# One attention step of an AdaLN block: a maximum unit placed before the second half context on TensorE

## The diff under test

The first maximum unit of a step moves from behind half context 1 to ahead of it. In step 7 of each chunk (`s % NT == NT - 1`) it stays where it was. Nothing is added or removed, and the other engines' instructions are as before.

```diff
                 if s + 1 < ALL_STEPS:
                     scores(s + 1, 2)
                     scores(s + 1, 3)
+                if first is not None and s % NT < NT - 1:
+                    max_scores(first)
                 add_ctx(s, 1)
-                if first is not None:
+                if first is not None and s % NT == NT - 1:
                     max_scores(first)
                 if s + 2 < ALL_STEPS:
                     scores(s + 2, 0)
```

## What the kernel has to compute

```python
h = _layernorm(x, axis=-1) * (1 + ca) + sa
x = x + ga * _L0_attn_ref(h, Wq, Wk, Wv, Wo)      # 16 heads, softmax(q k^T / sqrt(8)) v
h = _layernorm(x, axis=-1) * (1 + cb) + sb
x = x + gb * _L0_ffn_ref(h, ...)                  # top 2 of 8 experts for each token
```

## The kernel as it stood

| | us |
|---|---|
| median of 3 runs | 979.07 |
| the profiled execution | 981.34 |
| its span, first to last instruction | 979.5 |
| TensorE busy with matmuls | 867.4 (89%) |
| TensorE weight loads | 397.8 (41%) |
| VectorE busy | 777.6 (79%) |
| ScalarE busy | 760.2 (78%) |
| GpSimd busy | 370.4 (38%) |

### One profiled run, no edit

How to read it: one execution, slowest core, us unless ns; L and a number is a source line. 1 busy time by engine, 2 the same in 40 slices (tenths; PEclk the granted TensorE clock), 3 DMA queues, 4 the chain that set the end, 5 groups by cost and what they waited for, 6 DMA issues and landing times. The chain is left out here.

```text
span 979.5 us, 22096 instructions
## 1 busy us (share of the span) xinstructions
PE 867.4 (89%) x7998; PEld 397.8 (41%) x7998; DVE 777.6 (79%) x1051; ACT 760.2 (78%) x1636; POOL 370.4 (38%) x659
## 2 busy tenths in 40 slices
PE   6655999999999999999999999999999869998991
PEld 3330233333333233323323333332332269998991
DVE  7879799999998978998898899989886126643386
ACT  6640699999999888899988889998888847666660
POOL 8720710000003541350245126024512616477573
PEclk8775699999999999999999999999999979999996
DMA  5762034142330010170100011110000112122553
GB/s 140 270 243 99 2 148 178 35 148 90 110 129 34 2 34 3 51 226 30 34 3 33 2 37 44 34 34 2 2 2 5 42 50 65 53 69 80 145 144 90
DMA packets 60396, 72.07 MB, mean 74 GB/s; under 512 B 9950, under 2 KB 42213, under 8 KB 60289
## 3 DMA queue, kind: packets, MB, share of 16 engines
q1 hardware_dynamic: 55456, 61.82, 19.2%
q0 software_dynamic: 4544, 8.44, 2.6%
q10 hardware_dynamic: 288, 0.40, 0.1%
HBM read 30.08 MB, written 41.06 MB: 73 GB/s over the span
## 5 line engine op out<-in xcount | busy, mean ns | idle before, releaser
L928 DVE TENSOR_REDUCE half_max<-ps_max 128x2 f32<-128x1024 f32 x512 | 596.7, 1217 | 61.5 <-PE ps_max L737 60.3
L858 ACT ACTIVATE probs<-ps_scores 128x512 f32<-128x512 f32 x1024 | 553.8, 596 | 72.7 <-PE ps_scores L758 58.1
L773 PE MATMUL ps_ctx<-probs,v_grp 128*32 128x256 f32 x4096 | 329.2, 393 | 13.2 <-ACT probs L858 12.3
L737 PE MATMUL ps_max<-k_set,q_set 48*128 48x512 bf16 x1024 | 207.5, 400 | 35.2 <-DVE half_max L928 29.4
L758 PE MATMUL ps_scores<-q_set,k_set 51*128 51x512 bf16 x1024 | 206.5, 386 | 1.0 <-DMA q_set<-max_rows 0.8
L773 PEld LDWEIGHTS ps_ctx<-probs,v_grp 128*32 128x32 f32 x4096 | 80.9, 108 | 141.2 <-issue 71.9
L758 PEld LDWEIGHTS ps_scores<-q_set,k_set 51*128 51x128 bf16 x1024 | 73.1, 93 | 134.7 <-ACT probs L858 94.6
L737 PEld LDWEIGHTS ps_max<-k_set,q_set 48*128 48x128 bf16 x1024 | 49.8, 94 | 190.5 <-DVE half_max L928 105.9
L1586 ACT ACTIVATE hid<-ps_up,w_tile 128x128 f32<-128x128 f32 x312 | 89.2, 368 | 47.9 <-PE ps_up L1753 47.1
L1554 POOL DMA_INDIRECT y_rows<-y,slots_in x78 | 91.0, 1166 | 64.0 <-DVE y L1623 47.5
L663 POOL CAST max_parts<-row_max 128x16 bf16<-128x16 f32 x32 | 6.3, 196 | 278.3 <-DVE row_max L936 278.0
(11 more groups left out here) (204 smaller groups left out, 643.9 us busy)
## 6 DMA issues: line engine op xcount, KB each, us to landing
slots<-zero_rows SPq DMA_DIRECT2D x43, 387.0 KB, 4.7
q_terms<-parts SPq DMA_DIRECT2D x24, 256.0 KB, 3.1
k_terms<-parts SPq DMA_DIRECT2D x24, 256.0 KB, 3.2
q_set<-q_terms SPq DMA_DIRECT2D x32, 192.0 KB
k_set<-k_terms SPq DMA_DIRECT2D x32, 192.0 KB
slots_in<-slots SPq DMA_DIRECT2D x78, 64.5 KB, 1.9
rows<-y_rows SPq DMA_DIRECT2D x16, 256.0 KB, 4.8
q_set<-max_rows SPq DMA_DIRECT2D x128, 3.0 KB
```

The lines of the kernel that those rows point to most:

```text
L737: ins = pe.matmul(ps_max[n % 2][:, r * BANK:(r + 1) * BANK], q_set[g % SETS][rows, u, tile * P:(tile + 1) * P], k_set[g % SETS][rows, u, c ...
L773: ins = pe.matmul(ps_ctx[32 * head:32 * head + 32, columns], v_grp[g % 2][:, tile, head, :], probs[:, s % RING, head, columns], start=tile ...
L858: act.activation(probs[:, s % RING, place, :], ps_scores[n % BANKS_S][:], ACT.Exp, scale=float(HD) ** -0.5).then_inc(slot_taken, 1)
L928: dve.reduce_max(half_max[tile // HT % 2][:, c, 2 * u:2 * u + 2, tile % HT], ps_max[n % 2][:].rearrange("p (r n) -> p r n", r=2), axis=AX. ...
```

## Timing with the edit

Faster: a run takes 1.2% less time than it did.

The changed kernel took 967.6 us (median of 4 runs, 964.77 to 970.23) against 979.48 for the kernel before (4 runs), a ratio of 0.988 with an interval of 0.984 to 0.992. A second comparison of five rounds gave 967.4 against 978.91, a ratio of 0.986 (0.984 to 0.988). The forecast of 965.6 is a ratio of 0.986.

A forecast was written before the change was run, and what follows sets the result against it. TensorE's order, 2.22 us a step, was taken as the floor, with badly spaced hand-overs to VectorE costing waits above it. Chunk gains summed to 13.5 us, 979.07 to 965.6; range 962 to 973, the forecast's own 963.5 to 968.

The forecast's parts named there:

- the joints: TensorE's hand-overs in a step: unit behind scores 0.22 us, half context behind unit 0.31, scores behind half context 0.57.
- Rival 3: TensorE: the move opens a hidden weight load, 0.10 us more in each of 210 steps, 986.6 us; chance 0.08.
- Rival 2: ScalarE takes over, steps of 2.22 us in a row can't be held, time stays at 979 us; chance 0.07.
- Rival 4: TensorE isn't a bound at all; all VectorE waits but the half-clock start open to gain, 925.4 us; chance 0.03.
- The plain chunk: Chunk with no routing beside it: 19.73 us falls to 19.32, by 0.19 in step 2, 0.19 in 5, 0.04 in 6.
- The rules of the working: Plain chunk's step times from joint costs, units 0.05 us after their buffer's reduction ends, reductions 1.14 apart, extras in some steps.
- the waits of steps 3 and 7: Plain chunk: these waits of 0.14 us go but give nothing, since ScalarE ends those stretches at the same time.
- Chunks 10, 13 and 11: Chunks with routing: 10 and 13 gain 0.70 us each as VectorE's run starts earlier; 11 gains 0.88, waiting less for GpSimd.
- Rival 1: VectorE-bound chunks give nothing, as the first unit's wait holds back scores and exponentials there; 971.1 us; chance 0.12.
- The sum: Gains of all chunks with units in their steps added together, 13.5 us; last two chunks and mix phase move forward unchanged.
- Chunk 0: First attention chunk, beginning at half clock with no VectorE wait: gain of 0.23 us.
- Chunk 15: Chunk where scores wait for the row maxima's DMA: everything before it moves by some 0.33 us, gain 0.33.

The follow-up runs named there:

- half reductions: Old and new order, each with reductions over half of each unit's columns and a tenth of the exponentials' scale; 939.87 us old order, 940.73 us new order.
- all steps: Changed kernel with the first unit ahead of half context 1 in all eight steps, step 7 too; 975.0 us.

## Afterwards

### Why the prediction was right, and where it was off

**What bounds the kernel, and the joints.** Right. The moved joints cost what the rows of the same kinds said, 0.23 for a unit behind scores and 0.31 for half context 1 behind the unit, the one that no row had shown. The half reductions confirm that the order is free on TensorE. Rival 3 is out by these joints. Rival 2 is out too, as steps of 2.22 stand in a row, but ScalarE was only 0.09 us a step away. Rival 4 is out by the plain chunk's 19.30 with short reductions.

One reading of the prediction was wrong without harm. It gave half context 1 only 0.3 us of room before the third exponential of the same step. By the kernel that exponential, for step s + 2, waits for the half context 1 of step s - 1. The one that waits for step s comes a step later, so the room was some 2.5 us. Only the copy in step 7 stands close behind half context 1.

**The plain chunk.** Forecast 19.32, measured 19.30, with steps 1, 2, 5 and 6 at 2.22. The rules of the working gave each step: 2.22, 2.38, 2.52 and 2.22 for steps 2 to 5 against 2.22, 2.38, 2.50, 2.22. That the waits of steps 3 and 7 would give nothing, as ScalarE ends those stretches, was right as well.

**Chunks 10, 13 and 11.** Forecast gains of 0.70, 0.70 and 0.88; measured 0.67, 0.67 and 0.86 to 0.89. VectorE's unbroken run was not shortened, it began earlier: with the move in step 1 alone chunk 13 has all of its gain and chunk 10 0.53 of 0.67. Rival 1 is out.

**The sum.** Without chunks 0 and 15 it had 12.94 us, and 12.98 was measured.

**The two misses are terms of the sum.** Chunk 0 was put at 0.23 and gave 1.7 to 2.1, since I took the clock's rise as given and left it to chance in the range. The 0.23 itself was right for the steps at full clock (0.24); the rest is the earlier rise, which depends on the order of step 0 and on when that step begins. Chunk 15 was put at a gain of 0.33 and lost 0.32 in one pair of profiles and 0.36 in the other, both smaller than what the chunk varies by from profile to profile. The step that failed there is "everything before it moves": SyncE's queue moved by 9.27 us and the chunk by 9.60. The two misses cancel only in part, and 0.23 + 0.33 became 1.3 to 1.8.

**Luck in the total.** The profiled execution was forecast at 967.8 and took 964.77. Of the 3.1 us between them 1.2 lie before the first maximum unit and 0.6 behind the steps, where nothing changed, 1.85 in chunk 0, and chunk 15 takes 0.65 back. The median came out 2.0 above its forecast. That both are so near owes something to errors of either sign; the 12.98 against 12.94 in the steps without chunks 0 and 15 does not, as the second pair of profiles gives 12.9 again.

**Steps gained 14.2 to 14.7 us, the medians only 11.5 to 11.9.** The stretch behind the 240 steps took 234.0 and 232.4 us in two profiles of the old order and 233.4 and 236.6 in two of the new. The 236.6 has a second drop of the clock in it, behind a wait of 2.0 us for a slot's DMA:

```profile
919.60:923.00 3.40, 1.40 (x13) 1.21 (x12) 3.14 (x4) 1.32 (x5) 2.79 (x3) 1.00 0.52 135
923.00:926.40 3.40, 3.40 (x18) 3.40 (x17) 0.55 (x2) 1.44 (x6) 0.80 (x1) 0.50 0.29 67
```

In the second window the clock was 1.2 GHz and TensorE did 18 matmuls. Three of the thirteen profiles have such a drop in the last phase (the new order again, all steps, and the old order with half reductions), with 236.4 to 236.7 us for that stretch, and the ten without it 232.4 to 235.0. Such a drop may be why the changed kernel's runs lie at 963.5 to 965.7 and at 967.4 to 970.2, but only two of these nine runs have a profile (964.77 without it, 968.55 with it). The mean granted clock of the runs speaks for it in part: 0.948 to 0.950 in the five slower ones, 0.952 to 0.955 in three of the four faster ones, and 0.949 in the fourth. As one of the three profiles with the drop has the old order, I don't lay it on the change; whether the change makes it more frequent is open, since thirteen profiles are too few.

**The Trainium skill's rule.** The Trainium skill, "Perfetto Trace Analysis", Identifying the Most-Contended Engine, judges TensorE's headroom by the share of its weight loads and by MFU, the matmul work done against the peak. MFU was not worked out here. The weight-load share was 5.07 of 19.30 us in a plain chunk, and yet the chunk stayed at 19.30 when VectorE's busy time fell from 18.68 to 11.33. So the measurement goes against reading room on TensorE out of that share: in this chain of short dependent groups the order of the queue held, and the share does not show it.

### What to carry to other kernels

When two engines are both nearly full and share two buffers, look at the spacing of the hand-overs and not at the busy shares: two units 0.45 apart and then none for 1.8 us let the consumer run dry and the producer wait in turn, and an even spacing removed both for nothing. Check for each step who waits right behind the instruction that is delayed: in step 7 the same move costs 0.22 us a chunk. And a faster engine shows the queues that don't move with it, here SyncE's 18 us of weight transfers ahead of a small urgent one.

### What the runs showed of the hardware that I had not expected

The rise of the granted clock at the start of attention came either 4.7 to 5.8 us (ten profiles) or 9.0 to 9.2 us (three) after the first half context, with step 0 at 3.96 us in each. With the new order of two groups of matmuls in step 0 it was early eight times of eight, and with the old one twice of five. The three late ones began 38.60 to 38.77 us behind the clock's last fall; two with the new order that began at 38.54 and 38.67 were early. Both the order and the time of the start seem to count; five profiles at nearly the same distance are few.

The clock can fall for 3.4 us while TensorE works: in the last phase behind a wait of 2.0 us, and in one profile of the old order in chunk 21, from 560.4 to 563.8, behind a wait of 1.0 us for VectorE. There it cost nothing, since that chunk took 23.61 us where its like took 23.62; VectorE held it.

And SyncE took 5.3 to 6.1 us to issue the same 64 KB transfer, the third of the weights, in each of the eleven profiles with the weights in one place, behind a transfer of 2048 KB, which delays everything behind it in its queue. With the weights spread and that large one cut into eight, no issue of the weights took more than 1.34 us (two profiles).
